# Layout items of a dense position in one burst, and three VectorE operands in PSUM

### Which function is being tuned?

```python
q_tok = queries.reshape(-1, D)
qh = (q_tok @ Wq.T + bq).reshape(-1, H, 2, HALF)             # H = 8 heads
sub_scores = jnp.einsum('nhcf,hcef->nhce', qh, keys)         # 2 x 128 keys a head
s, idx = jax.lax.top_k(sub_scores, K)                        # K = 8
all_scores = (s[:, :, 0, :, None] + s[:, :, 1, None, :]).reshape(-1, H, K * K)
all_idx = (idx[:, :, 0, :, None] * E + idx[:, :, 1, None, :]).reshape(-1, H, K * K)
best_s, best_pos = jax.lax.top_k(all_scores, K)
indices = jnp.take_along_axis(all_idx, best_pos, axis=-1)    # of 128 * 128 experts
w_down, w_up = w_down_embed[indices], w_up_embed[indices]
x = jax.nn.gelu(jnp.einsum('nd,nhkd->nhk', q_tok, w_down))
vals = x * jax.nn.softmax(best_s, axis=-1)
out = jnp.einsum('nhk,nhkd->nd', vals, w_up)
```

### What does the change do?

All 16 layout items now stand in the second half of the dense position's head time 7, the down chunks in head times 0 to 7 and the up chunks in 8 to 15, two to each. The transposed expert numbers and weights stay in PSUM, where `make_hot` reads the numbers; only the weights are copied to SBUF. The ranks that `expert_numbers` compares with and the candidates' expert numbers lie in PSUM too. For that `split` is no longer doubled (six products in place of three), and the turned token moves to a bank which the queries use as well.

```diff
-DOWN_AT = {0: 3, 1: 3, 2: 3, 3: 3, 4: 2, 5: 2}
-UP_AT = {10: 3, 11: 3, 12: 3, 13: 3, 14: 2, 15: 2}
-LAY_AT = [12] * 2 + [13] * 2 + [14] * 2 + [15] * 2 + [16] * 2 + [17] * 2 + [18] * 2 + [19] * 2
-FIRST_HOT_AT = 11
+DOWN_AT = {0: 2, 1: 2, 2: 2, 3: 2, 4: 2, 5: 2, 6: 2, 7: 2}
+UP_AT = {8: 2, 9: 2, 10: 2, 11: 2, 12: 2, 13: 2, 14: 2, 15: 2}
+LAY_AT = [15] * ITEMS
+FIRST_HOT_AT = 13
+WEIGHTS_TAKEN = {0: 0, 2 * HEADS: 1}
...
-        cand_expert = take(HEADS * N_CAND)
...
-        split = take(3 * P).rearrange("p (c n k) -> p c n k", c=3, n=2)
-        coef = take(3 * P // 2).rearrange("p (c t) -> p c t", c=3)
+        split = take(3 * P // 2).rearrange("p (c k) -> p c k", c=3)
+        pair_weight = take(P // 2)
...
-        x_ps = m.ps[:, 0, 0:P]
-        split_ps = m.ps[:, 0, P:4 * P].rearrange("p (c t) -> p c t", c=3)
+        split_ps = m.ps[:, 0, 0:3 * P // 2].rearrange("p (c t) -> p c t", c=3)
+        rank_ps = m.ps[:, 0, 3 * P // 2:3 * P // 2 + N_CAND]
+        cand_expert = m.ps[:, 0, 2 * P:2 * P + HEADS * N_CAND]
+        x_ps = m.ps[:, 1, 3 * P:4 * P]
...
-                    last = nc.scalar.activation(hot, hot, ACT.Copy, scale=coef[:, 2, t:t + 1])
+                    last = nc.scalar.activation(hot, hot, ACT.Copy, scale=pair_weight[:, t:t + 1])
...
                 pe.wait_ge(xn_made, q + 1)
+                if not (isinstance(q, int) and q == 0):
+                    pe.wait_ge(q_biased, q * 2)
                 pe.transpose(x_ps, xn[b], m.ident[:, :]).then_inc(x_turned, 1)
...
-                    last = pe.transpose(split_ps[:, i, :], split[:, i].rearrange("p n k -> p (n k)"), m.ident[:, :])
+                    for side in range(2):
+                        part = slice(P // 2 * side, P // 2 * (side + 1))
+                        last = pe.matmul(split_ps[part, i, :], split[:, i, :], m.ident[:, part], start=True, stop=True)
...
-                dve.tensor_tensor(hits, bcast_last(top_no, N_CAND), bcast_mid(m.count[:, 0:N_CAND], HEADS * TOPK),
+                dve.tensor_tensor(hits, bcast_last(top_no, N_CAND), bcast_mid(rank_ps, HEADS * TOPK),
...
-                dve.tensor_copy(split[:, 0], bcast_mid(e1_no, 2))
-                dve.tensor_copy(split[:, 1], bcast_mid(e2_no, 2))
-                dve.tensor_copy(split[:, 2], bcast_mid(weight[GATHERED], 2)).then_inc(split_made, 1)
-
-            def take_coef(w):
-                dve.wait_ge(split_turned, w.d + 1)
-                for side in range(2):
-                    part = slice(P // 2 * side, P // 2 * (side + 1))
-                    last = dve.tensor_copy(coef[part], split_ps[part, :, P // 2 * side:P // 2 * (side + 1)])
-                last.then_inc(coef_made, 1)
+                dve.tensor_copy(split[:, 0], e1_no)
+                dve.tensor_copy(split[:, 1], e2_no)
+                dve.tensor_copy(split[:, 2], weight[GATHERED]).then_inc(split_made, 1)
+
+            def take_weights(d):
+                dve.wait_ge(split_turned, d + 1)
+                dve.tensor_copy(pair_weight, split_ps[:, 2, :]).then_inc(coef_made, 1)
...
-                                             bcast_last(coef[:, row, c * HOT:(c + 1) * HOT], EXP), ALU.is_equal)
+                                             bcast_last(split_ps[:, row, c * HOT:(c + 1) * HOT], EXP), ALU.is_equal)
...
-                    if w.dense and at % DENSE_STEPS == 0:
-                        take_coef(w)
+                    if w.dense and at in WEIGHTS_TAKEN:
+                        take_weights(w.r * DENSE + WEIGHTS_TAKEN[at])
...
+            dve.tensor_copy(rank_ps, m.count[:, 0:N_CAND])
```

### What did one profiled run look like?

One profiled execution on the slowest core, in us unless ns is written; L12 is line 12 of the kernel. 1 busy time (PEld: TensorE's weight loads), 2 busy tenths in 40 slices (PEclk: granted clock), 3 DMA queues, 4 the chain that ended last, 5 costly groups with the idle time before them and its releaser, 6 DMA issues.

```text
span 9537.9 us, 199805 instructions
## 1 busy us (share of the span) xinstructions
PE 7290.6 (76%) x59987; PEld 6846.4 (72%) x59987; DVE 6518.2 (68%) x33094; ACT 4572.8 (48%) x13754; POOL 6323.7 (66%) x6332
## 2 busy tenths in 40 slices
PE   8975777877777877877877877877877787787773
PEld 8953767767767767777777777776776776776763
DVE  4577677677677677667667767767767767767763
ACT  2242544544544544554554554454454454455442
POOL 0054777777776776776776776776676677677777
PEclk9997888878888888888888888888888888888886
DMA  5522656656655655655655665665665665565653
GB/s 182 165 91 81 206 168 203 204 167 194 212 169 190 210 172 185 207 181 177 209 187 170 211 192 164 207 200 165 200 207 165 194 213 167 189 213 170 193 174 99
DMA packets 599441, 1729.48 MB, mean 181 GB/s; under 512 B 132148, under 2 KB 175800, under 8 KB 598200
## 3 DMA queue, kind: packets, MB, share of 16 engines
q0 software_dynamic: 294912, 805.70, 27.9%
q1 hardware_dynamic: 251712, 876.85, 27.7%
q10 hardware_dynamic: 51688, 33.67, 1.2%
HBM read 1678.47 MB, written 18.61 MB: 178 GB/s over the span
## 4 chain that ended last, share of the span: by engine, by line
PE 49%; DVE 25%; issue 7%; ACT 6%; POOL 2%; DVEq 0%; DMA 0%; ACTq 0%; POOLq 0%
PE ps L1168 13%; PE ps L1197 11%; PE ps L1207 9%; PE ps L1183 9%; DVE big L1376 6%; DVE scratch L1363 4%; DVE big L1397 4%; PE ps L1151 4%; DVE scratch L1278 3%; PE ps L1141 3%; POOL big L988 2%; DVE scratch L1273 2%; ACT scratch L1061 2%; ACT scratch L1005 1%; ACT scratch L1078 1%
## 5 line engine op out<-in xcount | busy, mean ns | idle before, releaser
L988 POOL DMA_INDIRECT big<-in_table,scratch x6144 | 6132.4, 998 | 2523.4 <-issue 2000.5
L1183 PE MATMUL ps<-scratch 64*128 64x128 f32 x11776 | 1222.3, 367 | 1092.0 <-DVE big L1376 1071.1
L1207 PE MATMUL ps<-big,scratch 128*128 128x128 f32 x12288 | 1776.4, 306 | 219.4 <-ACT scratch L1078 123.5
L1183 PEld LDWEIGHTS ps<-scratch 64*128 64x128 f32 x11776 | 1056.5, 263 | 1227.0 <-issue 1205.4
L1078 ACT ACTIVATE scratch<-ident,scratch 128x128 f32<-128x128 f32 x6144 | 1873.6, 390 | 40.4 <-PE ps L1207 27.7
L1376 DVE TENSOR_TENSOR big<-big,ps 128x512 f32<-128x512 f32 x1472 | 942.0, 681 | 1376.7 <-PE ps L1183 1376.7
L1207 PEld LDWEIGHTS ps<-big,scratch 128*128 128x128 f32 x12288 | 1675.2, 219 | 277.0 <-ACT scratch L1078 122.3
L1061 ACT ACTIVATE scratch<-scratch 128x128 f32<-128x128 f32 x2944 | 930.0, 390 | 1739.7 <-DVE scratch L1363 1739.7
L1168 PE MATMUL ps<-scratch,big 128*128 128x128 f32 x11776 | 1478.3, 283 | 171.2 <-ACT big L1053 87.9
L1168 PEld LDWEIGHTS ps<-scratch,big 128*128 128x128 f32 x11776 | 1399.7, 195 | 226.0 <-ACT big L1053 123.5
L1397 DVE CUSTOM_DVE_ANT_0 big<-big,scratch 128x128 f32<-128x128 f32 x6144 | 1366.7, 285 | 176.2 <-DMA big<-in_table,scratch 174.8
(11 more groups left out here) (107 smaller groups left out, 5945.0 us busy)
## 6 DMA issues: line engine op xcount, KB each, us to landing
big<-in_down_t SPq DMA_DIRECT2D x736, 512.0 KB
big<-in_up_t SPq DMA_DIRECT2D x736, 512.0 KB
big<-in_table,scratch POOLq DMA_INDIRECT x6144
big<-in_x SPq DMA_DIRECT2D x168, 448.0 KB, 3.9
scratch<-hmid ACTq DMA_DIRECT2D x188, 64.0 KB, 2.0
out_h<-scratch ACTq DMA_DIRECT2D x142, 64.0 KB, 1.6
big<-scratch SPq DMA_DIRECT2D x35, 256.0 KB, 2.3
scratch<-big SPq DMA_DIRECT2D x35, 256.0 KB, 2.3
```

The lines of the kernel that those rows point to most:

```text
L988: pool.indirect_dma_start(out=rows[:, k, :], out_offset=None, in_=table, in_offset=bass.IndirectOffsetOnAxis(ap=experts[w.buf][:, k:k + 1] ...
L1183: last = pe.matmul(work_ps[(2 * c + side) % G_BANKS][:, i, :], hot1[c % HOT_BUFS][part, i * EXP:(i + 1) * EXP], hot2[c % HOT_BUFS][part, i ...
L1207: last = pe.matmul(up_ps, diag[:, i * P:(i + 1) * P], rows[:, head * TOPK + k, D:ROW], start=(head == 0 and k == 0), stop=(head == HEADS - ...
```

### How long did it take before?

| What | Value |
|---|---|
| median of 3 runs | 9537.69 us (9531.83 to 9540.96) |
| the profiled execution's own time | 9539.8 us |
| its span | 9537.9 us |
| TensorE matmul busy | 7290.6 us (76%) |
| VectorE busy | 6518.2 us (68%) |
| GpSimd busy | 6323.7 us (66%) |
| ScalarE busy | 4572.8 us (48%) |
| chain that ended last | PE 49%, DVE 25%, issue 7%, ACT 6%, POOL 2% |

### Faster or slower?

New time over old: 0.9267, so faster.

The changed kernel took 8840.05 us (median; 8833.32 to 8844.31). Against the kernel before (9539.33 us, median of four runs) the ratio is 0.9267, with a 95% interval of 0.9251 to 0.9283: 699 us less.

A forecast was written before the change was run, and what follows sets the result against it. No engine was taken to bound the layout stage, only mixed hand-overs; heads 110 + burst 56 + ends 4 = 170 us against 180, about 9.5 us over 46 positions, about 430 us: 9110 us, 8930 to 9440 in 8 of 10 cases.

The forecast's parts named there:

- main mechanism: Layout stage: no engine bounds its 96.5 us; TensorE and VectorE hand items to and fro, with heads' work getting in between.
- what the operands in PSUM are worth: Dense position: PSUM operands and dropped copies together are worth well under 1 us per position.
- the cap taken from GpSimd's waits: Gathers: gain at most 12.5 us a position, half of GpSimd's 25.0 us of waits in two positions.
- the length of the burst: Layout burst: 16 items at 3.5 us each cost 56 us, with making and scaling of one-hot matrices hidden in it.
- The head times: Outside the layout: 12 heads took 84 us, PE-bound; four more at 6.5 us each make 110 us in all.
- The sum, 170 us: Dense position: 110 us heads, 56 us burst and 4 us draining and refilling, 10 us less than 180.
- The strongest way to the other side: Dense position: four heads cost the same 40 us outside the layout, draining and refilling 5 us more: 9770 us; slower 0.15.

### Why was the prediction too cautious?

The measured time is 8840 us; 9110 us had been forecast, 8930 us as the lowest likely. Direction and main mechanism were right: a burst of layout items ends the mixing of TensorE's and VectorE's hand-overs with the heads' work. Three steps failed: what the operands in PSUM are worth, the cap taken from GpSimd's waits, and the length of the burst. The first and the third made the gain that was forecast too small; the cap held the range down.

**The main cause.** Putting the 16 layout items into one burst removes the head work that stood between them. With the items spread over four head times, VectorE did dot products and a choice of keys between two multiplications by layout products, and TensorE stood until the next multiplication was done: in one place for 4.46 us, over the whole run for 1071 us in 390 waits. In the burst, items follow each other every 2.91 us, and no such wait is longer than 1.3 us (556 us in all). A dense position fell from 180.4 to 164.9 us, which over the 45 spaces of 46 positions is the whole gain. The order alone, with all operands in SBUF, took 9038 us, 497 us less than before; the operands in PSUM alone, with the items spread as before, 9532 us, nothing less. With the operands in PSUM and the old chunk tables, moving the layout items into the burst took the time from 9532 to 8848 us, so that the even spread of the chunks is not the cause.

**The step on the operands failed.** The prediction priced the PSUM operands at well under 1 us a position, as it looked only at VectorE. VectorE indeed gained next to nothing: one operation of `make_hot`, the one-hot comparison, took 684 ns before and 681 ns after. What they freed was GpSimd. With the new order the operands are worth 198 us (9038 - 8840), 4.3 us a position; with the old order they are worth nothing (9532 against 9535 us), since GpSimd then only waited longer, 791 us in place of 523. The same short gathers thus paid only where the gathers held the time.

**The cap failed with it.** The prediction held that no more than half of GpSimd's 25.0 us of waits in two positions could be won, 12.5 us a position, as the gathers would then run without a break. With the order alone that is what was seen: GpSimd waited only 20 us for head sums in the whole run, its gathers made up 30% of the chain, where the changed kernel has 3%, and 10.7 us a position were won. But the cap took the length of a gather as given. It was 998 ns before, 1019 ns with the burst and all operands in SBUF, and 952 ns in the changed kernel, which won 15.5 us a position. There the cap was gone: without one gather in eight a dense position took 164.9 us, just as with all of them.

**The burst was mis-sized.** 16 items were put at 3.5 us each, 56 us, from two multiplications that follow each other in the chain, at 4102.79 and 4106.29 us. These were the first multiplication of one item and the second of the next. The timeline of the same trace has the first ones at 4102.77 and 4105.69 us, 2.92 us apart, and the burst took 46 us, with an item every 2.91 us. The right distance stood in the trace before:

```profile
4102.77 1.29 DVE L1376 TENSOR_TENSOR big<-big,ps 128x512 f32<-128x512 f32 x2 [2.57 <-PE ps L1183]
...
4105.69 1.28 DVE L1376 TENSOR_TENSOR big<-big,ps 128x512 f32<-128x512 f32 x2 [0.43 <-PE ps L1183]
```

**The head times were near, from a count that was not right.** Twelve heads were put at 84 us, four more at 6.5 us each, and the burst's ends at 4 us: 114 us outside the burst, where 164.9 - 46 = 119 us were measured. But the first of the six heads with up products was not in the 84 us: its 48 products stand in TensorE's timeline at 4145.59 us, 11 us ahead of the first up products on the chain (4156.84 us). So only 85.3 us lay between the last down and the first up products, not 96.5, and the twelve heads took 95 us (180.4 - 85.3). The four more cost 24 us with the burst's ends (119 - 95), where they had been put at 30.

The sum, 170 us, came out 5 us too long, from errors of +10 us (the burst) and -5 us (the heads). That a position took 169.7 us with the order alone is chance: its burst was no longer than that of the changed kernel, and the rest was held by the gathers. A right sum would not have saved the forecast either, as the cap of 12.5 us would have held it at about 8960 us.

**The strongest way to the other side did not come about.** It had the four displaced heads cost outside all that they had cost beside the layout, 40 us, and 5 us more at the burst's ends, 9770 us. They cost 24 us with the ends. Chunks beside them are not the reason: with the old chunk tables, where four heads have none, a position took 165.2 us.

**What in the operands stretched the gathers.** Gathers are stretched beside VectorE's one-hot comparison when both its inputs lie in SBUF, 1.36 in place of 0.95 us, and not when one input lies in PSUM. The Trainium skill, SBUF — State Buffer, section "Who interferes with whom", says that a VectorE instruction with two SBUF inputs contends with a GpSimd instruction that reads SBUF, because its second input comes through a read interface that they share. The trace agrees for the one-hot comparison (0.94 against 1.36 us), beside gathers that read their row numbers from SBUF (`scratch`). Little of it is seen beside the dot products, 0.29 us each and with two SBUF inputs as well: none of the 1300 gathers that lay mostly beside them in the changed kernel took more than 1.15 us, the mean being 973 ns. That it is this interface no run here shows by itself.

### What carries over to other kernels?

Where two engines hand small items to and fro, look in the chain for foreign work between the items, and put the items together; the foreign work then delays no hand-over. Before a cap is taken from another engine's waits, ask whether the change also alters how long that engine's operations take. Read the distance of two items from the same operation of both, and the ends of a stage from the timeline, as neighbouring rows of a chain can be different operations and the chain leaves out what nothing waited for. An operand in PSUM can shorten another engine's work and still be worth nothing until that engine sets the time: here 0 us with one order and 198 us with the other.

### What did the runs show of the hardware that was not expected?

- An indirect gather on GpSimd takes 0.95 us, and 1.36 us beside a VectorE comparison of 128 x 512 with both operands in SBUF, while that operation itself nearly keeps its length (687 ns with both in SBUF, 681 ns with one in PSUM).
- A gather costs nothing more beside VectorE's product of an SBUF and a PSUM operand (0.95 us beside L1379).
- In the burst TensorE's granted clock is 0.50, its lower level of 1.2 GHz, as the windows of the changed kernel show (span, busy us of PE, PEld, DVE, ACT and POOL, then PEclk, DMA share and GB/s). Ahead of it, at the full clock, TensorE was busy for 10.77 of 12 us; in the 6 us in which the clock fell, for 3.36 us. 16 layout products then take 2.10 us, where the first 16 of the burst, right behind the down products, took 1.16 us.

```profile
4108.00:4120.00 12.00, 10.77 (x102) 10.30 (x101) 3.30 (x31) 8.59 (x26) 8.95 (x11) 1.00 0.92 298
...
4132.00:4138.00 6.00, 3.36 (x36) 3.00 (x36) 2.72 (x10) 3.02 (x10) 4.48 (x6) 0.92 0.65 207
...
4156.00:4168.00 12.00, 8.66 (x70) 7.57 (x68) 10.11 (x17) 5.24 (x17) 9.18 (x10) 0.50 0.36 105
```

- This clock sets the distance of 2.91 us: in the chain it is 2.10 us of TensorE, 0.68 us of VectorE and 0.14 us of issue. In the run with the old chunk tables the first items of a burst, still with 1.16 us for 16 products, stand 2.39 us apart, as its timeline shows. By these rows the lower clock costs a burst about 8 us (16 x 0.52, an estimate).

```profile
2659.35 1.16 PE L1189 MATMUL ps<-scratch 64*128 64x128 f32 x16 [1.14 <-DVE big L1379]
2661.74 1.16 PE L1189 MATMUL ps<-scratch 64*128 64x128 f32 x16 [1.23 <-DVE big L1379]
```
